# A fused attention and expert kernel: the turn of the mixing weights set behind the output of the batch ahead of it, and five products split into tiles of 32 columns

## What was changed

Queries and keys, values, the attention's output product, the first layer's output product and the experts' output product are each issued as four matmuls over 32 stationary columns (and 32 partitions of the bank) instead of one over 128. The moving operand stays 128 or 256 columns wide. On TensorE the turn of the mixing weights moves from the end of a slot, ahead of the output of the batch before it, to the start of the next slot, directly ahead of `turn_fourth` of the next batch, which waits for ScalarE's copy of it. ScalarE's copy and the two transfers over DRAM move with it; the gate rows go ahead of `turn_weighed`, and `weigh` ahead of `turn_max`.

```diff
 def slot(at):            # SyncE
     stack_high(at(2))
     store(at(-4))
     shift(at(0), 1)
+    mix_down(at(-3))
+    mix_up(at(-3))
     stack_low(at(2))
     stack_mid(at(2))
     shift(at(1), 0)
     next_x(at(6))
-    mix_down(at(-2))
-    mix_up(at(-2))
 def slot(at):            # ScalarE
     hidden(at(-3), 2)
     nT_copy(at(2))
-    mix_copy(at(-3))
     exponential(at(-1), 6)
...
     max_high(at(0), 1)
+    mix_copy(at(-3))
     n4T_copy(at(-2))
 def slot(at):            # TensorE
     turn_max(at(0), 1)
+    turn_mix(at(-3))
     turn_fourth(at(-2))
     scores_to_weigh(at(0), 1)
     scores_to_reduce(at(1), 1)
+    gate_rows(at(-2))
     turn_weighed(at(-1))
-    gate_rows(at(-2))
...
     scores_to_weigh(at(0), 5)
+    weigh(at(0), 1)
     turn_max(at(1), 0)
-    weigh(at(0), 1)
     turn_third(at(3))
...
     weigh(at(0), 2)
-    turn_mix(at(-2))
     queries_keys(at(3))
     expert_out(at(-3), 0)
 def attended(b):         # likewise inner_out, queries_keys, value_rows, expert_out
     for t in range(TT):
-        ins = eng.matmul(bank_c[:, t * D:(t + 1) * D], onT[:, t * P:(t + 1) * P], w_o[:, :],
-                         start=True, stop=True)
+        for c in range(0, P, 32):
+            ins = eng.matmul(bank_c[c:c + 32, t * D:(t + 1) * D], onT[:, t * P + c:t * P + c + 32], w_o[:, :],
+                             start=True, stop=True)
 def turn_fourth(b):
     eng.wait_ge(n4_ok.sem, n4_ok.at(b))
-    if b.past(2):
-        eng.wait_ge(ob_ok.sem, ob_ok.at(b.ago(2)))
-    elif b.past(1):
+    if b.past(1):
         eng.wait_ge(mwT_ok.sem, mwT_ok.at(b.ago(1)))
 def turn_mix(b):
     eng.wait_ge(mw_ok.sem, mw_ok.at(b))
     eng.wait_ge(h_ok.sem, h_ok.at(b))
+    if b.past(1) and b.n + 1 < B:
+        eng.wait_ge(ob_ok.sem, ob_ok.at(b.ago(1)))
 def expert_out(b, t):
     if t == 0:
-        if b.n + 1 < B:
+        if b.n + 2 < B:
+            eng.wait_ge(h_ok.sem, h_ok.at(b.ago(-1)))
+        elif b.n + 1 < B:
             eng.wait_ge(mwT_ok.sem, mwT_ok.at(b.ago(-1)))
```

More of the change, by code:

```diff
@@ L461, in slot @@
                 next_x(at(6))
-                mix_down(at(-2))
-                mix_up(at(-2))
             def tail():
                 shift(Batch(29), 1)
+                mix_down(Batch(26))
+                mix_up(Batch(26))
                 stack_high(Batch(31))
@@ L471, in tail @@
                 shift(Batch(30), 0)
+                store(Batch(26))
+                shift(Batch(30), 1)
                 mix_down(Batch(27))
                 mix_up(Batch(27))
-                store(Batch(26))
-                shift(Batch(30), 1)
                 shift(Batch(31), 0)
+                store(Batch(27))
+                shift(Batch(31), 1)
                 mix_down(Batch(28))
                 mix_up(Batch(28))
-                store(Batch(27))
-                shift(Batch(31), 1)
                 mix_down(Batch(29))
@@ L1207, in tail @@
                 nT_copy(Batch(31))
-                mix_copy(Batch(26))
                 exponential(Batch(28), 6)
@@ L1214, in tail @@
                 weighed_copy(Batch(28), 1)
+                mix_copy(Batch(26))
                 n4T_copy(Batch(27))
@@ L1230, in tail @@
                 exponential(Batch(29), 6)
-                mix_copy(Batch(27))
                 exponential(Batch(29), 7)
                 exponential(Batch(30), 0)
+                mix_copy(Batch(27))
                 n4T_copy(Batch(28))
@@ L1249, in tail @@
                 exponential(Batch(30), 6)
-                mix_copy(Batch(28))
                 exponential(Batch(30), 7)
@@ L1255, in tail @@
                 weighed_copy(Batch(30), 1)
+                mix_copy(Batch(28))
                 n4T_copy(Batch(29))
@@ L1266, in tail @@
                 weighed_copy(Batch(31), 0)
-                mix_copy(Batch(29))
                 exponential(Batch(31), 6)
@@ L1270, in tail @@
                 weighed_copy(Batch(31), 1)
+                mix_copy(Batch(29))
                 n4T_copy(Batch(30))
@@ L2081, in inner_out @@
                     for f in range(FB):
-                        ins = eng.matmul(bank_a[:, t * D:(t + 1) * D], gT[:, f, t * P:(t + 1) * P],
-                                         w_outs[:, f, :], start=(f == 0), stop=(f == FB - 1))
+                        for c in range(0, P, 32):
+                            ins = eng.matmul(bank_a[c:c + 32, t * D:(t + 1) * D], gT[:, f, t * P + c:t * P + c + 32],
+                                             w_outs[:, f, :], start=(f == 0), stop=(f == FB - 1))
                 ins.then_inc(o_up.sem, 1)
@@ L2102, in queries_keys @@
                 for w in range(2):
-                    ins = eng.matmul(bank_a[:, w * N:(w + 1) * N], w_qkvs[:, w, :], nT[:, :], start=True, stop=True)
+                    for c in range(0, P, 32):
+                        ins = eng.matmul(bank_a[c:c + 32, w * N:(w + 1) * N], w_qkvs[:, w, c:c + 32], nT[:, :],
+                                         start=True, stop=True)
                 ins.then_inc(qk_up.sem, 1)
@@ L2116, in value_rows @@
                 for t in range(TT):
-                    ins = eng.matmul(bank_c[:, t * D:(t + 1) * D], nT[:, t * P:(t + 1) * P],
-                                     w_qkvs[:, 2, :], start=True, stop=True)
+                    for c in range(0, P, 32):
+                        ins = eng.matmul(bank_c[c:c + 32, t * D:(t + 1) * D], nT[:, t * P + c:t * P + c + 32],
+                                         w_qkvs[:, 2, :], start=True, stop=True)
                 ins.then_inc(v_up.sem, 1)
@@ L2173, in expert_out @@
                         eng.wait_ge(ob_ok.sem, ob_ok.at(b.ago(1)))
+                wide = 32
                 for j in range(HB):
-                    ins = eng.matmul(bank_d[:, t * D:(t + 1) * D], hidw[:, j, t * P:(t + 1) * P],
-                                     w_2[:, j, :], start=(j == 0), stop=(j == HB - 1))
+                    for c in range(0, P, wide):
+                        ins = eng.matmul(bank_d[c:c + wide, t * D:(t + 1) * D], hidw[:, j, t * P + c:t * P + c + wide],
+                                         w_2[:, j, :], start=(j == 0), stop=(j == HB - 1))
                 ins.then_inc(y_up.sem, 1)
@@ L2339, in tail @@
             def tail():
+                turn_mix(Batch(26))
                 turn_fourth(Batch(27))
@@ L2363, in tail @@
                 weigh(Batch(29), 2)
-                turn_mix(Batch(27))
                 scores_to_weigh(Batch(29), 7)
@@ L2370, in tail @@
                 scores_to_reduce(Batch(31), 0)
+                turn_mix(Batch(27))
                 turn_fourth(Batch(28))
@@ L2394, in tail @@
                 scores_to_weigh(Batch(30), 6)
-                turn_mix(Batch(28))
                 weigh(Batch(30), 2)
@@ L2403, in tail @@
                 weigh(Batch(30), 3)
+                turn_mix(Batch(28))
                 turn_fourth(Batch(29))
@@ L2417, in tail @@
                 weigh(Batch(31), 1)
-                turn_mix(Batch(29))
                 scores_to_weigh(Batch(31), 6)
@@ L2424, in tail @@
                 weigh(Batch(31), 3)
+                turn_mix(Batch(29))
                 turn_fourth(Batch(30))
@@ L2432, in tail @@
                 keep_warm(3)
-                turn_mix(Batch(30))
                 keep_warm(1)
@@ L2437, in tail @@
                 keep_warm(2)
+                turn_mix(Batch(30))
                 turn_fourth(Batch(31))
```

## The computation

```python
x = x + attn_like(layernorm(x), W_in, b_in, W_g, b_g, W_out, ...)   # x_inner @ W_g, silu gate, @ W_out, norm
# the second layer, on xn = layernorm(x)
q, k, v = heads(xn @ Wq), heads(xn @ Wk), heads(xn @ Wv)             # 16 heads of 8
attn = softmax(einsum('bhqd,bhkd->bhqk', q, k) / sqrt(8))
x = x + merge(einsum('bhqk,bhkd->bhqd', attn, v)) @ Wo
gate = xn2 @ Wg                                                      # 8 experts, the best 2 are kept
cw = sum(one_hot(topi) * softmax(topv))                              # mixing weights, per token and expert
h = relu(einsum('td,edh->teh', xn2, W1))
moe = einsum('ted,te->td', einsum('teh,ehd->ted', h, W2), cw)
x = x + moe
```

## Baseline

| what | value |
|---|---|
| median of three runs | 679.71 us (678.02 to 680.09) |
| the profiled execution | 678.66 us, its span 676.9 us |
| granted TensorE clock, mean | 0.997 of full speed |
| TensorE matmul (PE) | 654.1 us busy, 97% |
| VectorE (DVE) | 561.6 us, 83% |
| ScalarE (ACT) | 555.5 us, 82% |
| GpSimd (POOL) | 532.7 us, 79% |
| chain that ended last | PE 86%, DVE 4%, SP queue 3% |
| broadcast of the mixing weights, issue to landing | 4.0 us, median of 64 |

### Its profile

How to read it: one execution, slowest core, us unless ns; L and a number is a source line. 1 busy time by engine, 2 the same in 40 slices (tenths; PEclk the granted TensorE clock), 3 DMA queues, 4 the chain that set the end, 5 groups by cost and what they waited for, 6 DMA issues and landing times.

```text
span 676.9 us, 21268 instructions
## 1 busy us (share of the span) xinstructions
PE 654.1 (97%) x6978; PEld 440.7 (65%) x6978; DVE 561.6 (83%) x1658; ACT 555.5 (82%) x1153; POOL 532.7 (79%) x882
## 2 busy tenths in 40 slices
PE   7899899999999999999999999999999999999887
PEld 7886465666666666666666666666666666555466
DVE  5538789989998889988999888998899989878642
ACT  1155899999999999999999999999999999877731
POOL 6798787888888888888888898888888889741323
PEclk9899999999999999999999999999999999999999
DMA  4022233232333433423233343343333343322122
GB/s 106 16 55 58 60 77 88 71 92 67 95 88 97 96 78 92 96 72 95 70 88 89 96 97 85 85 97 87 80 73 83 88 97 88 78 77 66 42 74 53
DMA packets 98350, 54.02 MB, mean 80 GB/s; under 512 B 13761, under 2 KB 98241, under 8 KB 98241
## 3 DMA queue, kind: packets, MB, share of 16 engines
q1 hardware_dynamic: 98240, 52.67, 31.8%
HBM read 22.49 MB, written 4.46 MB: 40 GB/s over the span
## 4 chain that ended last, share of the span: by engine, by line
PE 86%; DVE 4%; SPq 3%; issue 2%; POOL 2%; ACT 2%; DMA 2%; POOLq 0%; ACTq 0%; DVEq 0%
PE bank_o L2014 18%; PE bank_s L1975 10%; PE bank_m L1958 10%; PE bank_d L2175 9%; PE bank_d L2153 8%; PE bank_a L2082 4%; PE bank_a L2103 4%; PE bank_a L2072 4%; PE bank_c L2030 3%; PE bank_c L2049 3%; SPq L364 2%; PE bank_d L2138 2%; PE bank_c L2117 2%; PE bank_c L1996 2%; PE bank_s L1905 2%
## 5 line engine op out<-in xcount | busy, mean ns | idle before, releaser
L1375 DVE TENSOR_REDUCE neg_max<-bank_m 128x4 f32<-128x1024 f32 x256 | 311.8, 1218 | 45.9 <-PE bank_m L1958 37.9
L925 ACT ACTIVATE probs<-bank_s 128x1024 f32<-128x1024 f32 x256 | 262.0, 1023 | 21.7 <-PE bank_s L1975 20.6
L2014 PE MATMUL bank_o<-probs,v_one 128*32 128x256 f32 x2048 | 136.8, 385 | 0.0
L749 POOL TENSOR_TENSOR hidw<-hid,mix_wide 128x512 f32<-128x512 f32 x64 | 80.3, 1273 | 31.0 <-DMA mix_wide<-mix_dram 31.0
L1958 PE MATMUL bank_m<-k_stack,q_stack 62*128 62x256 bf16 x1024 | 99.4, 272 | 4.4 <-DVE neg_max L1375 3.6
L1975 PE MATMUL bank_s<-q_stack,k_stack 64*128 64x256 bf16 x1024 | 99.6, 272 | 2.9 <-ACT probs L925 2.7
L2014 PEld LDWEIGHTS bank_o<-probs,v_one 128*32 128x32 f32 x2048 | 53.5, 109 | 45.9 <-issue 19.7
L2175 PE MATMUL bank_d<-w,hidw 128*128 128x128 f32 x512 | 70.3, 281 | 2.1 <-POOL hidw L749 1.5
L2175 PEld LDWEIGHTS bank_d<-w,hidw 128*128 128x128 f32 x512 | 63.8, 191 | 10.5 <-issue 7.2
L2153 PE MATMUL bank_d<-n4T,w_1s 128*32 128x256 f32 (+1 forms) x640 | 66.9, 381 | 0.8 <-ACT hid L1067 0.7
L1958 PEld LDWEIGHTS bank_m<-k_stack,q_stack 62*128 62x128 bf16 x1024 | 38.4, 94 | 37.7 <-issue 12.4
(11 more groups left out here) (130 smaller groups left out, 1355.9 us busy)
## 6 DMA issues: line engine op xcount, KB each, us to landing
mix_wide<-mix_dram SPq DMA_DIRECT2D x64, 256.0 KB, 4.0
q_stack<-parts SPq DMA_DIRECT2D x192, 64.0 KB, 2.3
k_stack<-parts SPq DMA_DIRECT2D x192, 64.0 KB, 2.1
xin<-in_L_attn_x_dram SPq DMA_DIRECT2D x32, 128.0 KB, 2.1
out_dram<-ob SPq DMA_DIRECT2D x32, 128.0 KB, 2.2
q_stack<-max_hi SPq DMA_DIRECT2D x64, 4.0 KB
q_stack<-max_lo SPq DMA_DIRECT2D x64, 4.0 KB
w<-in_L_ffn_W_dram SPq DMA_DIRECT2D x2, 256.0 KB, 3.2
```

The lines of the kernel that those rows point to most:

```text
L749: eng.tensor_tensor(hidw[:, :, ts], hid[:, b.turnof(2), :, ts], mix_wide[:, :, ts], ALU.mult)\
L925: eng.activation(probs[:, 2 * j % P_RING:2 * j % P_RING + 2, :, :].rearrange("p e t n -> p (e t n)"), bank_s[:, :], ACT.Exp).then_inc(p_ok ...
L1375: eng.tensor_reduce(neg_max[:, b.turnof(2), j // 4, :, j % 4, :], bank_m[:, :].rearrange("p (g t n) -> p g t n", g=2, t=TT), AX_X, ALU.max ...
L2014: ins = eng.matmul(bank_o[32 * j:32 * (j + 1), u * N:(u + 1) * N], v_one[:, k, t, PAIRS * rows + PAIR_ORDER[at], :], probs[:, (2 * at + ro ...
```

## Timing with the edit

The kernel now needs 6.8% more time.

| | before | after |
|---|---|---|
| median | 679.22 us (4 runs) | 725.35 us (720.82 to 729.01, 4 runs) |
| ratio | | 1.0679 (1.0652 to 1.0705) |
| span of the profiled execution | 676.9 us | 723.9 us |
| a steady slot, mean of 24 | 18.77 us | 20.11 us |

The kernel is 6.8% slower. A slot is measured from one turn of the mixing weights to the next: 24 of them take 450.5 us before (126.97 to 577.49 us) and 482.8 us after (132.92 to 615.67 us). That is 32 us of the 47 us by which the span grew. The first of these turns starts 5.9 us later than before because it has moved to a later place in its slot; the work around it has not slipped (the maximum of batch 5 is first reduced at 131.68 us before and at 131.98 us after). So the head costs nothing more, and the other 15 us came in the tail.

The account below looks back on a forecast made before the run. TensorE was taken to bound the steady slots; 0.45 (round trip) + 0.1 (late broadcast) - 0.3 (tiles and reordered turns) = 0.25 us a slot, times 27 is 7 us: 686.5 us, between 674 and 704, with a 0.62 chance of slower.

Parts of the forecast that it names:

- the price of the late broadcast: GpSimd's product: broadcast lands near 331.8 us, wanted at 329.51; about 2.3 us lost, mostly into idle time, 0.1 us a slot counted.
- The round trip: TensorE, mixing-weights turn to turn_fourth: waiting for ScalarE's copy idles it 0.4 to 0.5 us a slot, 0.45 in the sum.
- The tiles: Five products on TensorE: cheaper first weight load can give back about 0.4 us a slot; 0.2 us counted.
- The fear that 32-column pairs would issue too slowly: Narrow tiles on TensorE: load and matmul pairs may not issue every 27 ns; then the time passes 700 us.
- The reordered turns: TensorE's new order of turns: counted as a gain of 0.1 us a slot.

## Afterwards

### Why the prediction was wrong

The prediction was 686.5 us, between 674 and 704, with slower the likeliest; the time is 725.35 us. The direction held, the size did not.

**The main cause of the outcome.** The mixing weights are turned about a third of a slot later than before (5.9 us), and the transfer that broadcasts them is issued 5.8 us behind the turn, where it was 2.8 us. The broadcast lands after GpSimd is ready for it, so GpSimd's product of hidden rows and weights starts late, by 1.45 us in the mean of 24 steady slots (0.6 to 2.7). There it runs beside VectorE's small instructions of the expert choice, the cast and pick of the chosen experts above all. One of these then lasts until the GpSimd instruction beside it ends: pick has a median of 1.07 us in place of 0.19. VectorE is busy with them while TensorE needs the maximum of the scores, VectorE's reduction `neg_max`, and TensorE idles 0.9 us a slot (24.7 us in 27 slots). With the same order, but the product made independent of the broadcast, the kernel took 691.48 us in place of 725.35, pick was 0.19 us again, TensorE's wait for the maximum was gone, and a steady slot fell by 1.0 us, 24.5 us over 24 slots. With the order alone, in wide tiles, the kernel took 727.65 us; with the tiles alone 680.34 us.

**The step that failed** was the price of the late broadcast: the prediction let GpSimd lose about 2.3 us, then wrote "most of that falls into its idle time, and I count 0.1 us a slot". That the broadcast would land late was forecast well; the loss was 1.45 us in the mean, less than the 2.3 forecast. The price was ten times too low: the slot falls from 20.11 to 19.10 us when the product doesn't wait, 1.0 us. The prediction followed the delay down GpSimd's own queue only. It didn't ask which of VectorE's instructions the product would lie beside. The trace of before had the sign: the cast took 0.44 us (median) where its shortest was 0.16, and it ended at 313.28 us, just as the product ended, at 313.25:

```profile
310.74 2.51 POOL L749 TENSOR_TENSOR hidw<-hid,mix_wide 128x512 f32<-128x512 f32 x2
...
312.84 0.44 DVE L1550 CAST top_atf<-top_at 128x16 f32<-128x16 uint32 x1
```

The product only touched the start of that stretch of VectorE; a later one would cover more of it.

That the hold is real, and not only GpSimd's lateness handed on, two things show. In the 24 steady slots TensorE never waits for GpSimd's product; it waits for the maximum, and in 21 of them that wait is VectorE's extra time less 0.51 to 0.53 us. And each product was cut in two: GpSimd's work then took longer, 2.83 us in place of 2.52 for the whole, and the kernel still fell from 725.35 to 719.46 us, with pick at 0.52 us (median). The gain is 6 us and not the 24.5 us of the slots, since about three small instructions a slot were then caught in turn, each reading about half a microsecond where it takes 0.16 to 0.19 us unhindered.

The Trainium skill, page "SBUF — State Buffer", section "Who interferes with whom", states that VectorE and GpSimd share a pair of ports held for a whole instruction, that a VectorE instruction with two inputs in SBUF contends with a GpSimd one that reads SBUF, that casts can contend as well, and that tensor_reduce on trn2 never does. By that rule, pick beside the product is held, the cast can be, and neg_max isn't. The trace agrees: pick reads 1.07 us (median), the cast up to 1.24 us, and neg_max 1.22 us, as before; the 25 of it that lay beside a product took 1.21 to 1.23 us. The runs show the times; the ports themselves they do not show.

**The tail** was left out of the sum. It costs 15 us: from the turn of batch 25 to the end pass 108.3 us, against 99.4 less the 5.9 us by which the turn moved. There the batches are no longer laced with others, and GpSimd waited 49.1 us in five waits for the broadcast, against 31.0 in six before. With the product free of the broadcast this stretch takes 97.3 us, 11 us less; but since the kernel before waits there as well, not all of the 11 us need be lateness. The tail's own new order has a part that no run separates. TensorE's granted clock was at the lower of its two levels, half speed, from 647.2 to 650.5 us and from 671.1 to 674.4 us; ahead of the first TensorE was busy for 2.2 of 7 us, ahead of the second for 5.8 of 8. The tail of the kernel before stayed at full speed. At half speed these 6.6 us hold at most 3.3 us of work, so the lower clock costs about 3 us at most, an estimate from these lengths.

**The round trip** between the two turns was put at 0.45 us a slot and is 0.63 us, measured against the three turns that stand there in the kernel before (0.64 us): a wait of 0.58 us, and a turn behind it that starts from an idle TensorE. ScalarE copies the weighed rows and the maximum first. With the turn of the mixing weights set a place earlier, away from the turn of the normed rows, the kernel took 717.21 us; only 0.27 us a slot came back, since the maximum then was what TensorE waited for.

**The tiles** were given 0.2 us a slot. In the old order the usual slot is 0.06 us shorter with them and the mean slot 0.03 us longer. The attention's output gained 0.07 us and the second half of the experts' output 0.08, but queries and keys lost 0.13 us behind the turn of the mixing weights. That loss goes in the new order, where they follow another product in narrow tiles (0.86 us), and there the pieces of the five products add up to 0.2 us less than in the kernel before. The fear that 32-column pairs would issue too slowly was groundless: 32 of them took 0.87 us, 27 ns each.

**The reordered turns** gave 0.15 us at the turn ahead of queries and keys (0.22 us, once 0.37) and 0.08 at the gate, while scores and weigh behind their new neighbours lost 0.12: together near the 0.1 us counted.

For the slot with the product free of the broadcast the parts nearly close: +0.63 for the round trip, +0.12 for scores and weigh behind new neighbours, -0.15 and -0.08 for the turns and the gate, -0.2 for the tiles make +0.32 us; measured are 19.10 - 18.77 = +0.33 us. So without the hold a slot would have cost 0.33 us against the 0.25 forecast: the round trip came out 0.18 us dearer, and the 0.1 us set aside for GpSimd's delay was not needed. The 1.0 us above that is the landing.

Not settled is how much of the remaining time a sooner broadcast would win: the one kernel that made it sooner took 736.77 us, because the transfer of the maxima was then issued behind the broadcast and TensorE waited 0.98 us a slot for it.

### What to carry to other kernels

When a stage is moved later, look not only at its own queue but at what the engine beside it does at the new time: here a GpSimd product of 1.26 us, 1.45 us late in the mean, turned a VectorE instruction of 0.19 us into one of 1.07, and a hand-laced slot lost 5%. An instruction whose length varies from batch to batch at a constant shape, or that ends with one of another engine, is the sign, and it counts as busy time, not as a wait. And a split into narrow column tiles that streams the same columns moved single pieces here by 0.08 us down and 0.13 us up at most, so little should be expected of it.

### What the runs showed of the hardware

- Beside a GpSimd elementwise product of 1.26 us, VectorE's cast of 128x16 read up to 1.24 us in place of 0.17, pick up to 1.25 in place of 0.19, prob of 128x2 up to 1.29 in place of 0.16, and the reduction from PSUM stayed at 1.22 us. With GpSimd instructions of 0.73 us, pick read 0.52 us in the median and 0.75 at most.
- Sixteen records of a narrow-tiled product with 256 moving columns take 0.86 us behind another narrow product and 1.00 us behind a small turn of 16 columns; the wide form takes 0.87 us there.
- The 4 KB transfer of the maxima took 3.61 and 3.12 us to land in two slots of the kernel that issues it right behind a broadcast of two times 256 KB.
